# Adapter numbers first, B's loads shared between two issuers, and W_down in three rounded products per chunk

## The chip, the core and the metric

The kernel runs on one core of a Trainium2 chip. The metric is the device time of one execution in microseconds, the median of the runs. Its engines work side by side, each through its own instructions in order: TensorE (PE, with its weight loads PEld), VectorE (DVE), ScalarE (ACT), GpSimd (POOL) and SyncE (SP). Waits between them are on semaphores. DMA transfers are issued by SP and ACT, and, where they gather by an index, by POOL.

## The reference

Two residual layers over x of 32 batches x 32 tokens x 512. The change lies in the first, a gated feed-forward layer with a low-rank adapter for each batch; the second, attention over a paged cache, is untouched.

```python
def lora_add(base, inp, A, B):
    Ab = A[layer_idx][lora_indices]          # one adapter (of 16, rank 16) for each batch
    Bb = B[layer_idx][lora_indices]
    t = jnp.einsum('bri,bni->bnr', Ab, inp)
    return base + jnp.einsum('bor,bnr->bno', Bb, t) * SCALE
gate = lora_add(jnp.einsum('bnh,fh->bnf', x, W_gate), x, A_gate, B_gate)
up = lora_add(jnp.einsum('bnh,fh->bnf', x, W_up), x, A_up, B_up)
act = jax.nn.silu(gate) * up                 # 1376 wide
down = lora_add(jnp.einsum('bnf,hf->bnh', act, W_down), act, A_down, B_down)
x = x + down
```

## The kernel before

`build` (L1582) runs five parts one after the other, each a block that all engines enter and leave together: `ffn_up`, `ffn_down`, `qkv`, `attend` and `project`. The first two are edited.

`ffn_up` (L86) holds tokens along columns (T = 1024, two halves of 512) and walks the 1376 rows of W_gate and W_up in FC = 11 chunks of 125. Values are kept as a rounded fp32r part and the rest ("hi" and "lo"), and a product is three matmuls: hi x hi, hi x lo, lo x hi (`products`, L410). A matrix reaches its turned form by four TensorE transposes into a PSUM bank, an ACT copy that rounds (`hi_of`, `chunk_hi`) and a DVE subtract that keeps the rest (`lo_of`, `chunk_lo`).

What orders its front: ACT issues the four `ids` transfers (each batch's adapter number, spread to 16 partitions), `rank` (the partition's number modulo 16, a constant from memory), `own` (a mask) and then six loads of `rest`, the tails of all adapters' B (L265 to L275). DVE waits for `ids` and `rank` and makes `rows` = 16 x number + rank (L318 to L321). POOL clears `ident`, `wn` and `rest`, waits for `rows`, gathers the rows of A_gate and A_up (eight, L218) and of A_down (`load_ad(2)`, `load_ad(3)`); it then waits for `rest`, A and these two, copies 32 tails into B (L238), issues `load_ad(0)` and `load_ad(1)`, waits for all of B (`b_full`), and only then stages B's first chunk (`stage`, L247). SP loads x, `adapters` (the numbers again, in one partition, from which SP and POOL read registers), W's first two chunks, and, once `adapters` has landed, B of every batch, gate and up: 64 loads whose source address comes from a register (L181 to L187). TensorE turns x, then A, makes the low-rank products, turns the first W chunk, and then needs staged B (`turn(0, BG)`), all of A_down (`turn(0, AD)`) and B again before the first product of the chunk loop (`group(0, 0, 0)`).

`ffn_down` (L503) turns all of W_down and B_down first (15 banks of four transposes, copied out as fp32 by ACT and DVE in alternation, L577 and L600), while DVE makes the position tables as one chain of dependent instructions (`link`, L594 to L636). Then come NY = 8 output blocks of 128 x 512: 11 fp32 products (L679), two adapter products ahead of the last (L676), and for each block DVE adds both parts of the old x (L643, L646), SP stores the sum, ACT rounds it and DVE keeps the rest (L649).

Of the kernel before, what the change touches and what calls it, by code (L numbers as in the profile page):

```python
# [26 lines left out]
P = 128  # L27
# [58 lines left out]
def ffn_up(nc, io, keep):  # L86

    with ExitStack() as ctx:
# [33 lines left out]
        rank = sb("rank", [P, 1])  # L122
# [10 lines left out]
        ids_full, adapters_full, own_full = sem("ids_full"), sem("adapters_full"), sem("own_full")  # L133
        rows_done, rest_full, rest_gathered, ad_zero = sem("rows_done"), sem("rest_full"), sem("rest_gathered"), sem("ad_zero")
# [24 lines left out]

        with nc.Block() as block:  # L160
            @block.sync
            def _(sp):
# [3 lines left out]
                with nc.allow_non_contiguous_dma("the numbers of the adapters"):  # L166
                    sp.dma_start(keep["adapters"][:, :], io["adapter"].rearrange("(o b) -> o b", o=1)).then_inc(adapters_full, 16)
# [13 lines left out]
                for n in range(NG):  # L181
                    numbers = adapter_numbers(sp, keep, n, mybir.EngineType.SP)
                    for j in range(GB):
                        for g, b in enumerate((io["B_gate"], io["B_up"])):
                            sp.dma_start(b_of(GB * n + j)[0:PAD0, g, :],
                                         b[0, bass.ds(numbers[j], 1), 0:FC * PAD0, :]
                                         .rearrange("a (p j) r -> (a p) (j r)", j=FC)).then_inc(b_full, 16)  # L187
# [17 lines left out]
            def _(pool):  # L205
                nc.gpsimd.memset(ident[:, :], 0.0).then_inc(id_zero, 1)
# [55 lines left out]
            def _(a):  # L262
                with nc.allow_non_contiguous_dma("indices and constants"):
# [3 lines left out]
                    a.dma_start(rank[:, :], io["rank_of"]).then_inc(ids_full, 16)  # L267
                    a.dma_start(own[:, :], io["own"]).then_inc(own_full, 16)
                a.wait_ge(rest_zero, 1)
                for g, b in enumerate((io["B_gate"], io["B_up"])):  # L270
                    for first, end in ((PAD0, PAD0 + 16), (PAD0 + 16, FP)):
                        a.dma_start(rest[first:end, :, g, :], b[0, :, FC * first:FC * end, :]
                                    .rearrange("a (p j) r -> p a (j r)", j=FC)).then_inc(rest_full, 16)
                    with nc.allow_non_contiguous_dma("the last row of every adapter"):
                        a.dma_start(rest[FP:FP + 1, :, g, 0:RANK], b[0, :, W_ROWS_TAIL:F, :].rearrange("a f r -> f a r"))\  # L275
                            .then_inc(rest_full, 16)
# [40 lines left out]
            def _(dve):  # L317
                dve.wait_ge(ids_full, 16 * (NG + 1))  # L318
                nc.vector.tensor_scalar(rows[:, :], ids[:, :], float(RANK), rank[:, 0:1], ALU.mult, ALU.add)\
                    .then_inc(rows_done, 1)  # L320
                dve.wait_ge(own_full, 16)  # L321
# [28 lines left out]
                def mask_lora(n):  # L350
                    dve.wait_ge(lora_full, n + 1)
# [151 lines left out]
def ffn_down(nc, io, keep):  # L503

    with ExitStack() as ctx:
        sb = lambda n, s, d=F32: ctx.enter_context(nc.sbuf_tensor(n, s, d))
        sem = lambda n: ctx.enter_context(nc.semaphore(n))
        ident, xh, xl, act, td, tabA, tabB, wdn, bdn, wn, x1_s = (
            keep[k] for k in ("ident", "xh", "xl", "act", "td", "tabA", "tabB", "wdn", "bdn", "wn", "x1_s"))
        x1 = sb("x1", [P, 2, HALF])  # L510
        wdT = sb("wdT", [P, FC, D])
        bdT = sb("bdT", [P, NG, D])
        invf = sb("invf", [P, HD // 2])
# [6 lines left out]
        ang = sb("ang", [P, NT, HD // 2])  # L520
        turns = sb("turns", [P, NT, HD // 2])
# [4 lines left out]
        py = ctx.enter_context(nc.psum_tensor("py", [P, 4, 512], F32))  # L526
# [3 lines left out]
        tp_full = [sem(f"tpd_full{i}") for i in range(2)]  # L530
        tp_done = [sem(f"tpd_done{i}") for i in range(2)]
        y_full, x_sum, x1_done, x1_hi, x1_lo = (sem(n) for n in ("y_full", "x_sum", "x1_done", "x1_hi", "x1_lo"))
        x1_stored = [sem(f"x1_stored{i}") for i in range(2)]
        rope, halves, wq_full = sem("rope"), sem("halves"), sem("wq_full")
        NB = FC + NG
        NY = KD * 2
        ROPE_REDUCED = 5 + NT + 2 + 3 + 1 + 1

        def bank_copy(n):
            bank = tp[:, n % 2, :].rearrange("p (k m) -> p k m", m=P)  # L540
            if n < FC:
                return wdT[:, n, :].rearrange("p (k m) -> p k m", m=P), bank
            return bdT[:, n - FC, :].rearrange("p (m k) -> p k m", k=KD), bank

        with nc.Block() as block:
            @block.sync
            def _(sp):
                sp.dma_start(wn[:, :, :], io["Wq"][0:4 * HD, :].rearrange("(i p) h -> p i h", p=P))\
                    .then_inc(wq_full, 16)
                with nc.allow_non_contiguous_dma("a few indices and weights to all partitions"):  # L550
# [5 lines left out]
                    sp.dma_start(invf[:, :], io["inv_freq"].partition_broadcast(P)).then_inc(small_full, 16)  # L556
                for n in range(NY):
                    sp.wait_ge(x1_done, n + 1)
# [3 lines left out]
                for i in range(2):  # L562
                    sp.wait_ge(x1_stored[i], 16 * NY // 2)

# [1112 lines left out]
```

## Time and profile before

| What | Value |
|---|---|
| Median of 3 runs (range) | 1555.91 us (1555.0 to 1557.13) |
| The profiled execution | 1553.21 us, span 1551.4 us |
| Busy share of the span: PE, PEld | 96%, 83% |
| DVE, ACT, POOL | 58%, 46%, 31% |
| Mean granted TensorE clock | 0.986 |

The span runs from the first to the last instruction of the profiled execution; a little under 2 us of its time lie around it. Times in the rows are microseconds from the span's start unless marked ns. A row `DVE a L1 <- PE b L2` says that the instruction of line 1 waited for that of line 2.
### The profile page before, as it was taken

The page shows a single profiled execution, that of the slowest core. Times are in us where ns is not written, and L with a number is a line of the kernel's source. Part 1 is how long each engine was busy: PE and PEld are TensorE (multiplying, and loading weights), DVE is VectorE, ACT ScalarE, POOL GpSimd, SP SyncE. Part 2 cuts the span into 40 slices and gives each one's busy share as a digit, 9 for nine tenths or more (in the row PEclk, how much of TensorE's full clock was granted, in tenths as well). Part 3 has the DMA queues.
Part 4 walks back from the last instruction along what each step waited for, and adds up shares of the span by engine and source line. Part 5 has one row for each costly group of instructions (what it writes and reads, how often), then busy time and mean ns, then how long its engine had stood idle before and what let it go on. Part 6 is the DMA issues. An engine that isn't in the chain of part 4 may idle for free. (4 is left out here: it accounts for less than half of the span.)

```text
span 1551.4 us, 27424 instructions
## 1 busy us (share of the span) xinstructions
PE 1483.5 (96%) x8888; PEld 1280.6 (83%) x8888; DVE 894.2 (58%) x2351; ACT 719.6 (46%) x1853; POOL 484.0 (31%) x896
## 2 busy tenths in 40 slices
PE   3599999998999999998999999999999999999999
PEld 3488887545888888886999999999999999978887
DVE  2222222523666666753888788788788888733333
ACT  2211111102444445852666666666666666633332
POOL 4500000001333333313555555555555555100000
PEclk9799999999999999998999999999999999999999
DMA  8401003103565665575555555555555555583431
GB/s 223 128 27 36 32 14 106 39 28 95 178 189 176 184 190 174 174 247 202 177 191 190 191 191 191 191 191 191 191 190 191 189 192 209 175 283 111 136 109 55
DMA packets 170552, 239.55 MB, mean 154 GB/s; under 512 B 19293, under 2 KB 112637, under 8 KB 169278
## 3 DMA queue, kind: packets, MB, share of 16 engines
q1 hardware_dynamic: 148900, 165.31, 33.9%
q0 software_dynamic: 19648, 72.03, 13.7%
q10 hardware_dynamic: 1882, 0.67, 0.3%
q8 instruction: 65, 1.06, 0.3%
q14 instruction: 57, 0.47, 0.1%
HBM read 179.24 MB, written 58.72 MB: 153 GB/s over the span
## 5 line engine op out<-in xcount | busy, mean ns | idle before, releaser
L1432 PE MATMUL pS<-kg,qb 128*128 128x288 f32 (+1 forms) x1024 | 282.1, 399 | 8.1 <-PEq L780 4.7
L1325 ACT ACTIVATE pr<-pr,nmax 128x544 f32<-128x544 f32 x256 | 191.7, 749 | 211.1 <-DVE nmax L1382 211.1
L1455 PEld LDWEIGHTS pO<-pT,vg 128*128 128x128 f32 x2048 | 268.7, 192 | 13.1 <-ACT pT L1334 0.3
L1455 PE MATMUL pO<-pT,vg 128*128 128x128 f32 x2048 | 270.1, 275 | 0.2 <-ACT oo L1342 0.2
L1382 DVE CUSTOM_DVE_ANT_0 pr<-pS,mask,rstd_b 128x544 f32<-128x544 f32 x256 | 200.6, 784 | 75.7 <-PE pS L1432 71.9
L1151 POOL COPY kg<-kc 128x256 f32 x512 | 189.4, 421 | 121.3 <-PE pS L1432 87.9
L1432 PEld LDWEIGHTS pS<-kg,qb 128*128 128x128 f32 x1024 | 176.8, 193 | 38.8 <-issue 5.8
L1061 POOL TENSOR_TENSOR rr<-kg 128x512 f32<-128x512 f32 x80 | 103.3, 1292 | 196.3 <-DVE kg L1017 196.3
L1441 PE MATMUL pP<-ident,pr 128*128 128x128 f32 x1024 | 160.7, 280 | 0.0
L1133 PE MATMUL pp<-wTh_q,xh 128*128 (+1 forms) x384 | 157.6, 410 | 1.4 <-DVE wTl_q L959 1.4
L1135 PE MATMUL pp<-wTh_q,xl 128*128 (+1 forms) x384 | 150.4, 392 | 0.0
L1134 PE MATMUL pp<-wTl_q,xh 128*128 (+1 forms) x384 | 150.1, 391 | 0.0
L1334 ACT ACTIVATE pT<-pP 128x512 f32<-128x512 f32 x256 | 148.1, 578 | 0.0
L1294 POOL DMA_INDIRECT vg<-in_L_cond_v_cache_dram,row x128 | 124.5, 973 | 57.3 <-issue 31.2
L1395 DVE TENSOR_SCALAR pr<-pr,inv 128x512 f32<-128x512 f32 x256 | 133.1, 520 | 0.0
L926 ACT ACTIVATE kg<-pp 128x512 f32<-128x512 f32 x80 | 47.9, 599 | 142.5 <-PE pp L1135 142.5
L1014 DVE TENSOR_TENSOR kg<-pp,kc 128x512 f32<-128x512 f32 x80 | 55.3, 692 | 97.0 <-ACT kg L926 96.9
L1441 PEld LDWEIGHTS pP<-ident,pr 128*128 128x128 f32 x1024 | 108.4, 141 | 0.7 <-issue 0.4
L1569 PE MATMUL acc<-wh,oh 128*128 128x512 f32 x256 | 100.6, 393 | 3.3 <-DVE ol L1553 3.3
L1574 PE MATMUL acc<-wl,oh 128*128 128x512 f32 x256 | 100.9, 394 | 0.0
L1575 PE MATMUL acc<-wh,ol 128*128 128x512 f32 x256 | 100.4, 392 | 0.0
L1403 DVE TENSOR_TENSOR pTn<-pN,pTn 32x128 fp32r<-32x128 f32 x256 | 74.0, 289 | 44.8 <-ACT pTn L1333 39.9
(192 smaller groups left out, 2615.9 us busy)
## 6 DMA issues: line engine op xcount, KB each, us to landing
q_s<-qvo SPq DMA_DIRECT2D x64, 256.0 KB, 2.4
qb<-q_s SPq DMA_DIRECT2D x64, 256.0 KB, 4.3
o_s<-oo SPq DMA_DIRECT2D x32, 512.0 KB, 5.3
vn<-v_s SPq DMA_DIRECT2D x192, 64.0 KB, 2.7
on<-in_L_cond_Wo_dram SPq DMA_DIRECT2D x16, 512.0 KB, 4.7
wo_s<-wo SPq DMA_DIRECT2D x16, 512.0 KB, 3.6
kn<-in_L_cond_k_cache_dram SPq DMA_DIRECT2D x16, 512.0 KB, 4.5
v_s<-qvo SPq DMA_DIRECT2D x16, 512.0 KB, 3.1
```

Source lines behind the costliest of these rows:

```text
L1133: nc.tensor.matmul(pp[:, t % NP, :], xh[:, k, at], h, start=(k == 0), stop=False)
L1134: nc.tensor.matmul(pp[:, t % NP, :], xh[:, k, at], l, start=False, stop=False)
L1135: mm = nc.tensor.matmul(pp[:, t % NP, :], xl[:, k, at], h, start=False, stop=(k == KD - 1))
L1151: return nc.gpsimd.tensor_copy(kg[:, n].rearrange("p h s -> p (h s)"), keep["kc"][:, bass.ds(number, 1)].rearrange("p o h s -> p (o h s)"))
L1294: pool.indirect_dma_start(out=vg[i][:, c, :], out_offset=None, in_=io["v_rows"], in_offset=bass.IndirectOffsetOnAxis(ap=row[:, i, c:c + 1] ...
L1325: nc.scalar.activation(pr[:, k % 4, 0:NKEY], pr[:, k % 4, 0:NKEY], ACT.Exp, bias=nmax[:, i:i + 1], scale=-1.0, accum_out=total[:, i:i + 1] ...
L1334: nc.scalar.activation(pT[:, i, :], pP[i][:, :], ACT.Copy).then_inc(pt_done, 1)
L1382: nc.vector.tensor_tensor_reduce(out=pr[:, k % 4, 0:NKEY], in0=pS_keys, in1=mask[:, m % 2, :], scale=rstd[:, m % 2, k % HK:k % HK + 1], sc ...
L1395: nc.vector.tensor_scalar(pr[:, k % 4, 0:L], pr[:, k % 4, 0:L], inv[:, i:i + 1], None, ALU.mult)\
L1432: mm = nc.tensor.matmul(pS_keys[:, keys], qb[h // HH][:, h % HH, :], kg[m % 2][:, first_page:end_page, h, :], start=True, stop=True)
L1441: nc.tensor.transpose(pP[i][:, P * c:P * (c + 1)], pr[:, k % 4, P * c:P * (c + 1)], ident[:, :])
L1455: nc.tensor.matmul(out, vg[m % 2][:, c, HD * h:HD * (h + 1)], pT[:, i, P * c:P * (c + 1)], start=(c == 0), stop=False)
```

## The change

In `ffn_up`, `rank` is no longer loaded: POOL counts the partitions (an iota, its first instruction) and DVE takes the number modulo 16. `adapters` moves from SP's queue, where it stood behind x, to ACT's, behind the four `ids`. The six loads of `rest` move from ACT to SP, ahead of B. SP issues B for 24 of the 32 batches; ACT issues the last eight, one batch after each rounding of A. DVE waits for `own` only where it first uses it.

In `ffn_down`, W_down is no longer turned ahead and its products are three fp32r matmuls. The work goes in NSTEP = 22 steps: for each half of the output rows (two blocks of 128), 11 chunks; a step turns two 128 x 128 pieces of W_down, rounds them and the chunk of `act` (ACT: `hi_of`; DVE: rest of W_down and of the first half; POOL: rest of the second half) and makes the 12 matmuls of four output blocks, which stay in four PSUM banks. Three buffers (NS) hold the parts of three steps. The last two steps of a half run block by block, with the adapter products between them, and end in `y_full`. B_down's turns lie in steps 4 to 7, the position chain is cut into pieces behind DVE's steps, and POOL adds the old x's two parts ahead of time. The small loads are issued ahead of Wq's.

```diff
@@ ffn_up @@
-        rank = sb("rank", [P, 1])
+        rank = sb("rank", [P, NG], I32)
...
+        def load_b(eng, batch, number):
+            for g, b in enumerate((io["B_gate"], io["B_up"])):
+                eng.dma_start(b_of(batch)[0:PAD0, g, :], b[0, bass.ds(number, 1), 0:FC * PAD0, :]
+                              .rearrange("a (p j) r -> (a p) (j r)", j=FC)).then_inc(b_full, 16)
...
-                with nc.allow_non_contiguous_dma("the numbers of the adapters"):
-                    sp.dma_start(keep["adapters"][:, :], io["adapter"].rearrange("(o b) -> o b", o=1)).then_inc(adapters_full, 16)
...
                 sp.wait_ge(adapters_full, 16)
-                for n in range(NG):
+                sp.wait_ge(rest_zero, 1)
+                for g, b in enumerate((io["B_gate"], io["B_up"])):
+                    for first, end in ((PAD0, PAD0 + 16), (PAD0 + 16, FP)):
+                        sp.dma_start(rest[first:end, :, g, :], b[0, :, FC * first:FC * end, :]
+                                     .rearrange("a (p j) r -> p a (j r)", j=FC)).then_inc(rest_full, 16)
...
+                for n in range(NG - 1):
                     numbers = adapter_numbers(sp, keep, n, mybir.EngineType.SP)
                     for j in range(GB):
...
+                        load_b(sp, GB * n + j, numbers[j])
...
+                nc.gpsimd.iota(rank[:, :], pattern=[[0, NG]], base=0, channel_multiplier=1).then_inc(rank_ready, 1)
+                pool.wait_ge(rank_ready, 1)
...
-                    a.dma_start(rank[:, :], io["rank_of"]).then_inc(ids_full, 16)
+                    a.dma_start(keep["adapters"][:, :], io["adapter"].rearrange("(o b) -> o b", o=1)).then_inc(adapters_full, 16)
...
+                a.wait_ge(adapters_full, 16)
+                last = adapter_numbers(a, keep, NG - 1, mybir.EngineType.Activation)
                 for n in range(NA):
                     hi_of(aTh[n], NX + n)
+                    load_b(a, GB * (NG - 1) + n, last[n])
...
-                dve.wait_ge(ids_full, 16 * (NG + 1))
-                nc.vector.tensor_scalar(rows[:, :], ids[:, :], float(RANK), rank[:, 0:1], ALU.mult, ALU.add)\
-                    .then_inc(rows_done, 1)
-                dve.wait_ge(own_full, 16)
+                dve.wait_ge(rank_ready, 1)
+                nc.vector.tensor_scalar(rank[:, :], rank[:, :], RANK - 1, None, ALU.bitwise_and).then_inc(rank_done, 1)
+                dve.wait_ge(rank_done, 1)
+                dve.wait_ge(ids_full, 16 * NG)
+                nc.vector.scalar_tensor_tensor(out=rows[:, :], in0=ids[:, :], scalar=float(RANK), in1=rank[:, :],
+                                               op0=ALU.mult, op1=ALU.add).then_inc(rows_done, 1)
@@ ffn_down @@
+        NS = 3
...
+        def slot_free(eng, s):
+
+            q = s - NS
+            if q < 0:
+                return
+            if q % FC >= FC - 2:
+                eng.wait_ge(y_full, 4 * (q // FC + 1))
+            else:
+                eng.wait_ge(step_done, (FC - 2) * (q // FC) + q % FC + 1)
...
+                def lo_of_act(s):
+                    pool.wait_ge(act_hi, 2 * s + 1)
+                    nc.gpsimd.tensor_tensor(acl[:, s % NS, 1, :], act[:, s % FC, half(1)],
+                                            ach[:, s % NS, 1, :].bitcast(F32), ALU.subtract).then_inc(act_lo1, 1)
...
+                for s in range(2, NSTEP):
+                    lo_of_act(s)
+                    if s in (5, 6, 7, 8):
+                        old_x(s - 5)
+                    if s in (16, 17, 18, 19):
+                        old_x(s - 12)
...
+                def hi_of(s):
+                    slot_free(a, s)
+                    for h in (1, 0):
+                        nc.scalar.activation(ach[:, s % NS, h, :], act[:, s % FC, half(h)], ACT.Copy).then_inc(act_hi, 1)
+                    a.wait_ge(wd_turned, s + 1)
+                    nc.scalar.activation(wdh[:, s % NS, :, :], tp[:, s % 2, 0:2 * P].rearrange("p (k m) -> p k m", m=P),
+                                         ACT.Copy).then_inc(wd_hi, 1)
...
+                def lo_of(s):
+                    dve.wait_ge(act_hi, 2 * s + 2)
+                    nc.vector.tensor_tensor(acl[:, s % NS, 0, :], act[:, s % FC, half(0)],
+                                            ach[:, s % NS, 0, :].bitcast(F32), ALU.subtract).then_inc(act_lo0, 1)
+                    dve.wait_ge(wd_hi, s + 1)
+                    nc.vector.tensor_tensor(wdl[:, s % NS, :, :], tp[:, s % 2, 0:2 * P].rearrange("p (k m) -> p k m", m=P),
+                                            wdh[:, s % NS, :, :].bitcast(F32), ALU.subtract).then_inc(wd_lo, 1)
...
+                    if s == 2:
+                        positions()
...
+                def products(n, s):
+                    i, h = block_of(n)
+                    m, at, out = i % 2, s % NS, py[:, bank_of(n), :]
+                    wh, wl = wdh[:, at, m, :], wdl[:, at, m, :]
+                    nc.tensor.matmul(out, wh, ach[:, at, h, :], start=(s % FC == 0), stop=False)
+                    nc.tensor.matmul(out, wh, acl[:, at, h, :], start=False, stop=False)
+                    return nc.tensor.matmul(out, wl, ach[:, at, h, :], start=False, stop=(s % FC == FC - 1))
...
+                for s in range(NSTEP):
+                    c, first = s % FC, 4 * (s // FC)
...
+                    ready(s)
...
+                    if c < FC - 2:
+                        for n in range(4):
+                            mm = products(first + n, s)
+                            if n == 1:
+                                turn(s + 2)
+                        mm.then_inc(step_done, 1)
+                        if BDS <= s < BDS + NG:
+                            turn_b(s - BDS)
+                        continue
+                    ready(s + 1)
+                    pe.wait_ge(bd_done, NG)
+                    for n in range(4):
+                        products(first + n, s)
+                        adapters(first + n)
+                        products(first + n, s + 1).then_inc(y_full, 1)
+                        if n in (1, 2) and s + 1 + n < NSTEP:
+                            turn(s + 1 + n)
```

## Rows read from the trace of the kernel before

**Rows 1.** Busy time by stage: stretch, us, each engine's, PEclk, DMA share, GB/s
```profile
core 0: us, PE busy (x) PEld busy (x) DVE busy (x) ACT busy (x) POOL busy (x), PEclk, DMA share, GB/s
54.00:60.00 6.00, 0.00 (x0) 0.00 (x0) 0.00 (x0) 0.00 (x0) 4.17 (x9) 0.50 0.70 181
...
270.00:275.00 5.00, 4.77 (x24) 3.95 (x24) 2.08 (x3) 1.71 (x4) 1.52 (x6) 0.67 0.70 206
...
300.00:364.00 64.00, 64.00 (x165) 30.98 (x163) 15.30 (x23) 4.41 (x7) 0.00 (x0) 1.00 0.08 29
```

**Rows 2.** Waits of the first 130 us: in total, times, longest
```profile
DVE rows L319 <- DMA rank<-rank_of: 18.0, 1, 18.0
PE tp_a L451 <- POOL kc L254: 17.7, 1, 17.7
POOL kc L218 <- DVE rows L319: 10.9, 1, 10.9
POOL kc L254 <- DMA kg<-in_L_cond_B_up_dram: 7.3, 1, 7.3
```

**Rows 3.** Timeline of POOL, first 130 us: start, us, line, operation [idle before]
```profile
19.12 1.10 POOL L218 DMA_INDIRECT kc<-in_L_cond_A_gate_dram,rows  x1 [10.93 <-DVE rows L319]
...
57.61 0.94 POOL L223 DMA_INDIRECT kc<-in_L_cond_A_down_dram,rows  x1 [0.17 <-issue]
65.81 0.55 POOL L254 COPY kc<-bg 128x448 f32<-128x448 f32 x1 [7.26 <-DMA kg<-in_L_cond_B_up_dram]
```

**Rows 4.** Timeline of SP's queue, first and last of B's 64 loads
```profile
11.52 0.58 SPq L185 DMA_DIRECT2D bg<-in_L_cond_B_gate_dram  x1
...
60.23 0.40 SPq L185 DMA_DIRECT2D kg<-in_L_cond_B_up_dram  x1
```

**Rows 5.** DMA issues by line: count, size, median us to landing (front; W_down stage)
```profile
kc<-in_L_cond_A_down_dram,rows POOLq DMA_INDIRECT x3, 7.2
...
own<-own_of ACTq DMA_DIRECT2D x1, 8.0 KB, 12.9
...
invf<-inv_freq SPq DMA_DIRECT2D x1, 32.0 KB, 12.1
```

**Rows 6.** The tile adapters: ns min/median/max, first to last start in us
```profile
L81 SPq TENSOR_LOAD <-adapters x4: 522/526/722, 10.6 to 52.3; - x4
```

**Rows 7.** Timeline of TensorE around the front, the chunk loop's end and W_down
```profile
66.60 1.76 PE L451 MATMUL tp_a<-ident,kc 128*128 128x128 f32 x7 [17.74 <-POOL kc L254]
...
69.96 0.78 PE L413 MATMUL pg<-xh,wTh 128*128 128x512 f32 x1
70.53 0.63 PE L414 MATMUL pg<-xl,wTh 128*128 128x512 f32 x1
70.96 0.63 PE L415 MATMUL pg<-xh,wTl 128*128 128x512 f32 x1
...
251.95 0.39 PE L413 MATMUL pu<-xh,wTh 128*128 128x512 f32 x1
...
253.99 0.28 PE L413 MATMUL pu<-lh,bTh 128*128 128x256 f32 x1
...
268.78 1.22 PE L664 MATMUL tp_d<-ident,bg 128*128 128x128 f32 x8 [1.79 <-PEq L160]
...
281.81 8.85 PE L679 MATMUL py<-kc,wdT 128*128 128x512 f32 x20 [1.16 <-ACT bdT L580]
...
301.67 9.60 PE L679 MATMUL py<-kc,wdT 128*128 128x512 f32 x22
311.11 1.03 PE L676 MATMUL py<-kg,bdT 128*128 128x256 f32 x4
```

**Rows 8.** The tile x in W_down: ns min/median/max, first to last start in us
```profile
L643 DVE TENSOR_TENSOR x<-py,xh x8: 684/692/693, 300.9 to 364.6; 128x512 f32<-128x512 f32 x8
...
L588 ACT ACTIVATE xh<-x x8: 629/629/632, 302.4 to 366.0; 128x512 fp32r<-128x512 f32 x8
```

**Rows 9.** Groups by line: busy us, mean ns of one, idle before
```profile
L1061 POOL TENSOR_TENSOR rr<-kg 128x512 f32<-128x512 f32 x80 | 103.3, 1292 | 196.3 <-DVE kg L1017 196.3
...
L347 DVE TENSOR_TENSOR ll<-kg,lh 128x512 fp32r<-128x512 f32 x4 | 3.6, 907 | 0.0
```

More of the change, by code:

```diff
@@ L180, in _ @@
                 sp.wait_ge(adapters_full, 16)
-                for n in range(NG):
+                sp.wait_ge(rest_zero, 1)
[3 more added lines that the diff above has]
+                                     .rearrange("a (p j) r -> p a (j r)", j=FC)).then_inc(rest_full, 16)
+                    with nc.allow_non_contiguous_dma("the last row of every adapter"):
+                        sp.dma_start(rest[FP:FP + 1, :, g, 0:RANK], b[0, :, W_ROWS_TAIL:F, :].rearrange("a f r -> f a r"))\
+                            .then_inc(rest_full, 16)
+                for n in range(NG - 1):
                     numbers = adapter_numbers(sp, keep, n, mybir.EngineType.SP)
                     for j in range(GB):
[L184 to L187, printed above, removed]
+                        load_b(sp, GB * n + j, numbers[j])
                 for c in range(2, FC):
@@ L507, in ffn_down @@
         sem = lambda n: ctx.enter_context(nc.semaphore(n))
[L508 to L511, printed above, removed]
+        ident, xh, xl, act, td, tabA, tabB, wdn, bdn, wn, x1_s, early = (
+            keep[k] for k in ("ident", "xh", "xl", "act", "td", "tabA", "tabB", "wdn", "bdn", "wn", "x1_s", "early"))
+        NS = 3
+        NXS = 4
+        wdh = sb("wdh", [P, NS, 2, P], F32R)
+        wdl = sb("wdl", [P, NS, 2, P], F32R)
+        ach = sb("ach", [P, NS, 2, HALF], F32R)
+        acl = sb("acl", [P, NS, 2, HALF], F32R)
         bdT = sb("bdT", [P, NG, D])
+        x1 = early[:, T:T + NXS * HALF].rearrange("p (n t) -> p n t", t=HALF)
+        ang, turns = (early[:, T + NXS * HALF + 512 * i:T + NXS * HALF + 512 * (i + 1)]
+                      .rearrange("p (t d) -> p t d", t=NT) for i in range(2))
         invf = sb("invf", [P, HD // 2])
@@ new lines, in tables @@
+                def tables(z, first):
+                    cos_t, sin_t = ((tabA[:, z, :, 0:hh], absa, wqk[:, z, 0:hh]), (tabB[:, z, :, 0:hh], ang, wneg[:, z, hh:HD])) \
+                        if first else ((tabA[:, z, :, hh:HD], absa, wqk[:, z, hh:HD]), (tabB[:, z, :, hh:HD], ang, wqk[:, z, 0:hh]))
+                    for dst, trig, w in (cos_t, sin_t):
+                        link(nc.vector.tensor_tensor(dst, trig[:, :, :], w.unsqueeze(1).to_broadcast([P, NT, hh]), ALU.mult))
+                for s in range(2):
+                    lo_of(s)
@@ new lines, in _ @@
+                for s in range(NSTEP):
+                    if s % FC == FC - 1:
+                        first = 4 * (s // FC)
+                        new_x(first)
+                        new_x(first + 1)
+                        x1_lo_of(first)
+                        new_x(first + 2)
+                        x1_lo_of(first + 1)
+                        if s + 2 < NSTEP:
+                            lo_of(s + 2)
+                        new_x(first + 3)
+                        x1_lo_of(first + 2)
+                        x1_lo_of(first + 3)
+                    elif s + 2 < NSTEP:
+                        lo_of(s + 2)
+                    if s == 2:
+                        positions()
+                    if 3 <= s <= 6:
+                        angles(2 * s - 6)
+                        angles(2 * s - 5)
+                    if s == 7:
+                        whole_turns()
+                    if s in (8, 9, 11):
+                        less_turns(two_pi_parts()[min(s - 8, 2)])
+                    if s == 12:
+                        size_of_angles()
+                    if s == 15:
+                        sines()
+                    if 16 <= s <= 19:
+                        tables((s - 16) // 2, s % 2 == 0)
@@ L665, in _ @@
[L665 to L681 removed]
+                        src = bdn[:, k, P * g:P * (g + 1)]
```

231 lines of the change are left out of this document (121 added, 110 removed).

## The prediction

> **What bounds the kernel now.** I read the busy time by stage first, then the waits of the first 130 us, then the POOL, SP and TensorE rows around the largest wait, and last the W_down stage. TensorE is busy almost everywhere, so only stages count in which it stands still or works longer than its products need. There are two, and the change edits both.
>
> The front: TensorE is idle from 48.9 us (66.60 less 17.7), when its early work ends, to 66.60; in 54 to 60 us it has no instruction at all and its granted clock is at the lower level (0.50, 1.2 GHz) [rows 1]. That 17.7 us wait is for POOL's staging copy, which itself waits 7.3 us for the last load of B [rows 2]. But POOL is no free resource ahead of that: it issues its first gather at 19.12, only after the row numbers, which wait 18.0 us for the small `rank` transfer, and it ends its last A_down issue at 57.61 + 0.94 = 58.55 [rows 2, 3]. B's 64 loads leave SP between 11.52 and 60.63 [rows 4]. So two chains end close together: SP's loads (65.81 with landing) and POOL's (58.55, then 6 to 7 us of landing).
>
> W_down: from 268.78 [rows 7] to 364.6, when the last sum starts [rows 8]. First W_down is turned whole, then eight output blocks follow with TensorE busy all the time [rows 1]. A block is 11 fp32 products in 9.44 us (301.67 to 311.11), 0.858 us each, two records per product [rows 7], and two adapter products.
>
> **W_down's products in rounded parts.** Each of the 88 fp32 products becomes three fp32r products of the same 128x512 shape. The kernel runs this form already: nine of them take 251.95 to 253.99, 0.227 us each [rows 7]. 264 x 0.227 = 59.8 us against 88 x 0.858 = 75.5 us. The 16 adapter products stay fp32: eight blocks from 281.81 [rows 7] to 364.6 [rows 8] are 10.35 us each, less 9.44 leaves 0.9 for two, 16 x 0.45 = 7.2 us. The 44 + 16 turns stay too, now between products. Eight take 1.22 us at the head of the stage, 0.15 each with start and end [rows 7], and a stream must be below that; I take 0.10, so 6.0 us (bounds 5 to 9).
>
> The old stage spent 13.0 us on turning before its first product, paced by the copies of ACT and DVE. The new one starts after one step's lead: ACT rounds two 512 column halves at 0.63 each and a half-width part of W_down (about 0.4), then DVE subtracts (about 0.7 for its last part with the hand-over) [rows 8], 2.4 us. Sum: 2.4 + 59.8 + 7.2 + 6.0 = 75.4 us.
>
> Two additions. In 270 to 275 us the granted clock is 0.67 on average [rows 1], that is 3.3 us at the lower level, after TensorE had waited 1.79 us [rows 7]. It will wait at least as long here, and now products lie in that stretch, not turns that wait for copies: half of 3.3, 1.7 us. Second, at the seam of the two halves three buffers hold the last two steps until all four blocks are summed; walking the order of ACT and DVE there gives 0.1 to 0.5 us of wait. 77.4 us against 95.8, **18.4 us gained**. At the end, one of DVE's two sums per block has moved to POOL ahead of time, so the last block reaches its store 0.69 us earlier [rows 8]. Together 19.1 us.
>
> That rests on feeders that keep up with a step of 12 x 0.227 + 2 x 0.10 = 2.9 us. ACT: 0.63 + 0.63 + 0.4 = 1.7, with an adapter copy in four steps 2.8. DVE: 0.69 + 0.4, with tables 2.5. POOL: one subtract, 1.29 as in the next stage [rows 9]; in eight steps also the old x, 2.6. All fit, and the buffers let a step be made two steps ahead. DVE's position chain now stands in its order at the third step and waits for the small loads, whose last, invf, lands 12.1 us after issue [rows 5], about 15.5 us into the stage; the subtract queued behind it is wanted at about 18 us, so at most 0.5 us is lost.
>
> One shared resource could spoil this. DVE's subtract of two SBUF tiles took 907 ns on average while POOL copied [rows 9], against 692 for the same shape alone [rows 8]: the two slow each other. The Trainium skill, "SBUF — State Buffer", section "Who interferes with whom", says that a DVE instruction with two SBUF inputs and a GpSimd instruction that reads SBUF exclude each other for a whole instruction. By that rule (the 907 ns agree) the steps with tables and old x hold the port for 2.6 + 0.69 + 1.4 = 4.7 us of a 2.9 us step; a rival below prices it.
>
> **The front.** Row numbers now need only `ids`; `rank` is counted by POOL (one iota ahead of the identity) and masked by DVE. When `ids` land is not in a row. They are issued ahead of `rank` on the same queue, so no later than 17.97; `adapters`, one small transfer, allows SP its first number load at 10.6 [rows 6], a bound from below. `own`, right behind, takes 12.9 us [rows 5], so the queue is slow; I take the middle, 14.3, 3.7 us earlier (0 to 7.4). POOL's chain from first gather to last A_down issue then moves whole: 58.55 to 54.9, last issue start 53.9. A_down lands a median 7.2 us after issue [rows 5] where B's loads ran beside it; those will be nearly through, so 5.5: 59.4. From the first turn at 66.60 to the first product at 69.96 are 3.36 us [rows 7], of which the B turns (about 0.9) are done earlier: first product at 61.9, 8.1 us sooner. TensorE now restarts in two pieces, so more of the first products fall at the lower level, 0.43 each (70.53 to 70.96 [rows 7]): some four more, minus 0.8. **7.3 us gained** (0 to 12).
>
> What moves past what: SP loses `adapters` and gets six loads of B's tail ahead of B; ACT gets `adapters` behind four `ids`, and 16 loads of B between its eight roundings of A. A pair of loads costs SP about 1 us, so ACT's roundings come every 1.7 us, not 0.9; the lora products behind them wait, but end near 48 to 50 us, under the cover of the wait for A_down. SP's own 48 loads start later: `adapters` now lands with `ids` (14.3, not 10.6), six tail loads at the old average of 49.1/64 = 0.77 us are 4.6, and 48 x 0.77 is 36.9: 56 us, landed by 58 to 61, as first product 62 to 65. So SP's chain is just level with POOL's if the old average holds, and earlier if its slow first third was the crowd of W and A loads.
>
> **Sum.** The profiled execution is 1553.2 us; 19.1 + 7.3 = 26.4 gives 1526.8. The median of the runs, 1555.9, lies 2.7 above that execution, so 1529.5 is forecast as median.
>
> **Rivals.**
> 1. B stays the bound. `adapters` lands near 18, SP starts B near 23, and the front gains 0 to 4 us: 1532 to 1537. For it: SP's old average, and `adapters` behind four element-wise transfers. Against: a quarter of B has its own issuer. The Trainium skill, "DMA: Bandwidth & Descriptors", section "Issuing engines are not separate DMA queues", says that a second issuer saves issue time alone, the 16 engines being shared; by that rule the gain ends where those are full, and 0.70 of them were busy in 54 to 60 us [rows 1], so it agrees only in part.
> 2. The small transfers come through quickly, row numbers by 11 us, and A and A_down land with less beside them: front 11 to 14 us, 1522 to 1526.
> 3. Port and feeders stretch W_down's steps. Excess 1.8 us in four steps and 0.7 in four, 10 us without the two-step lead, which absorbs some 4: 4 to 10 us lost, 1533 to 1539.
> 4. Slower: TensorE waits a little in every step and the clock stays at the lower level through the stage. Products at 0.43 cost 264 x 0.20 = 53 us more and the adapters and turns 13: 26.4, less the 1.7 already counted, turns into a loss of 38, 1594. It decides once some 130 products run at 0.43. Against it: the old stage's products began at 281.81 after a wait of 1.16 us [rows 7] and ran at the full level from there on [rows 1].
> 5. The change doesn't gain in W_down because a step costs the feeders 4.2 us or more: within 0.2%.
>
> **How the numbers follow.** Forecast 0.55 (1524 to 1533); rival 1 0.20; rival 2 0.10; rival 3 0.09; rival 4 0.04; rival 5 0.02. Range 1521 to 1539, which leaves out rivals 4 and 5 and the far ends. A measurement of this kernel tells about 0.2% (3 us) from no change; faster 0.94, same 0.02, slower 0.04.
>
> **What would show it.** In the profile after: fp32r products of W_down 0.227 apart and the stage about 19 us shorter from first turn to last sum; a granted clock below 1 only in its first 5 us; POOL's first gather near 15.4 and last A_down issue near 55; the first product of the chunks near 62, released by A_down (by a B load, were rival 1 true). Wrong would be: waits of TensorE on POOL or ACT in many steps, a clock of 0.50 inside the stage, or first gathers still near 19.

## The result and the profile after

| | Before | After |
|---|---|---|
| Median of 7 runs (range) | 1555.91 us (1554.6 to 1557.13) | 1550.56 us (1549.93 to 1552.05) |
| The profiled execution, its span | 1553.21 us, 1551.4 us | 1552.05 us, 1550.3 us |
| Mean granted TensorE clock | 0.986 | 0.981 |
| First product of the chunks | 69.96 us | 70.97 us |
| W_down, first turn to last sum | 268.78 to 364.56 us | 270.60 to 361.81 us |
| First product of the next stage | 373.92 us | 370.88 us |

The ratio is 0.997 (0.996 to 0.998): 5.3 us faster, where 26.4 were forecast and 1521 was the low end, 1539 the high end of the range. The front gave nothing: its first product came 1.0 us later, not 8.1 sooner. W_down's stage took 91.2 us, not 77.4. The two profiled executions lie only 1.2 us apart, inside the scatter of the runs, so sums below are made within one trace, and kernels are compared by their medians.

The busy time of the changed kernel by stage (stretch, us, busy time and instructions of each engine, granted clock, DMA share, GB/s), to be held against [rows 1]:

```profile
core 0: us, PE busy (x) PEld busy (x) DVE busy (x) ACT busy (x) POOL busy (x), PEclk, DMA share, GB/s
54.00:60.00 6.00, 0.00 (x0) 0.00 (x0) 0.00 (x0) 0.00 (x0) 5.62 (x14) 0.53 0.59 131
60.00:66.00 6.00, 1.11 (x4) 0.71 (x4) 0.69 (x1) 0.60 (x1) 2.88 (x7) 0.50 0.83 267
66.00:72.00 6.00, 3.01 (x11) 2.45 (x12) 1.08 (x2) 0.60 (x1) 0.74 (x2) 0.50 0.13 51
72.00:78.00 6.00, 6.00 (x27) 4.98 (x26) 0.74 (x2) 1.05 (x2) 0.00 (x0) 0.76 0.01 3
268.00:275.00 7.00, 3.05 (x12) 2.17 (x11) 4.66 (x8) 3.76 (x8) 3.68 (x3) 0.84 0.02 0
275.00:300.00 25.00, 25.00 (x114) 20.50 (x113) 16.73 (x27) 12.14 (x23) 18.10 (x19) 0.91 0.15 50
300.00:330.00 30.00, 28.00 (x129) 22.31 (x128) 21.62 (x32) 15.46 (x32) 11.09 (x9) 1.00 0.09 36
330.00:364.00 34.00, 26.40 (x110) 20.57 (x108) 26.70 (x31) 10.25 (x20) 15.75 (x10) 0.95 0.08 31
364.00:375.00 11.00, 8.03 (x26) 6.25 (x27) 2.83 (x5) 2.39 (x4) 0.48 (x4) 0.54 0.67 217
```

TensorE still stands idle from 54 to 60 us, and for two thirds of 60 to 72, at a granted clock of 0.50 to 0.53. In W_down from 300 us on, where it was busy in every microsecond before [rows 1], it now has gaps: 28.0 of 30 us and 26.4 of 34. Of the stretches behind the front, the clock is below 1 in 268 to 300, 330 to 364 and 364 to 375.

**The front.** POOL's timeline of the changed kernel, which answers to [rows 3]:

```profile
14.16 1.11 POOL L229 DMA_INDIRECT kc<-in_L_cond_A_gate_dram,rows  x1 [5.74 <-DVE rows L328]
...
25.59 0.95 POOL L234 DMA_INDIRECT kg<-in_L_cond_A_down_dram,rows  x1 [0.17 <-issue]
42.60 13.86 POOL L249 COPY bg<-kc 32x352 f32 x28 [16.06 <-issue]
...
59.79 0.94 POOL L234 DMA_INDIRECT kc<-in_L_cond_A_down_dram,rows  x1 [0.17 <-issue]
60.78 0.55 POOL L265 COPY kc<-bg 128x448 f32<-128x448 f32 x1
```

The first gather goes at 14.16, 5.0 us sooner than at 19.12; that edit did what it says. But the copies of B's tails begin at 42.60 after an idle time of 16.06 us (before: 40.47, shown further down), and with them A_down's last gather moves to 59.79 (57.61 before). The staging at 60.78 no longer waits for B. SP's queue shows where the tails went, their six loads (grouped two, one, two, one), the first load of B, and the load that follows B's last:

```profile
12.35 0.79 SPq L188 DMA_DIRECT2D kc<-in_L_cond_B_gate_dram  x2
...
13.85 6.42 SPq L188 DMA_DIRECT2D kc<-in_L_cond_B_up_dram  x2
20.31 5.30 SPq L191 DMA_DIRECT2D kc<-in_L_cond_B_up_dram  x1
26.88 0.37 SPq L163 DMA_DIRECT2D bg<-in_L_cond_B_gate_dram  x1
...
58.47 0.36 SPq L180 DMA_DIRECT2D wn<-in_L_cond_W_gate_dram  x1
```

Six loads take 13.3 us to issue, and B starts at 26.88 where it started at 11.52 [rows 4]. By the trace's semaphore events the last tail lands at 41.54 us (31.39 before). TensorE at the end of the front, against [rows 7]:

```profile
61.57 1.11 PE L461 MATMUL tp_a<-ident,kc 128*128 128x128 f32 x4 [12.03 <-POOL kc L265]
68.97 0.92 PE L461 MATMUL tp_a<-ident,kc 128*128 128x128 f32 x3 [6.28 <-DMA kc<-in_L_cond_A_down_dram,rows]
...
70.97 0.76 PE L423 MATMUL pg<-xh,wTh 128*128 128x512 f32 x1
71.53 0.63 PE L424 MATMUL pg<-xl,wTh 128*128 128x512 f32 x1
```

It turns B at 61.57, five microseconds sooner than before, and then waits 6.28 us for A_down; the first products run 0.43 us apart (71.53 less the next start, 71.96).

**W_down.** TensorE at the stage's head and at three of its waits (start, us, line, operation, idle before and what ended it):

```profile
270.60 0.73 PE L775 MATMUL tp_d<-ident,bg 128*128 128x128 f32 x4 [1.78 <-PEq L166]
273.49 0.79 PE L797 MATMUL py<-ach,wdh 128*128 128x512 f32 x1 [2.16 <-DVE wdl L683]
...
306.58 0.47 PE L797 MATMUL py<-ach,wdh 128*128 128x512 f32 x1 [1.13 <-DVE wdl L683]
...
345.00 0.50 PE L797 MATMUL py<-ach,wdh 128*128 128x512 f32 x1 [1.78 <-DVE wdl L683]
...
350.81 0.47 PE L797 MATMUL py<-ach,wdh 128*128 128x512 f32 x1 [2.53 <-DVE wdl L683]
...
351.81 1.91 PE L805 MATMUL py<-kg,bdT 128*128 128x256 f32 x4
```

All these waits are for DVE's `wdl`, the last thing that a step needs. Taken from start to start, what exceeds the 0.23 us between two products adds up to 1.29, 0.13, 0.91, 0.28, 1.15, 1.95 and 2.70, together 8.4 us, ahead of steps 9, 12, 13, 14, 18, 19 and 20. After the longest the adapter products at 351.81 take 1.91 us for four records where the next four, at full level, take 1.02. DVE's and POOL's instructions in the stage (count, busy us, mean ns):

```profile
L680 DVE TENSOR_TENSOR acl<-kc,ach 128x512 fp32r<-128x512 f32 x22 | 28.7, 1305 | 12.7 <-ACT ach L636 12.4
L683 DVE TENSOR_TENSOR wdl<-tp_d,wdh 128x256 fp32r<-128x256 f32 x22 | 9.1, 413 | 5.0 <-ACT wdh L638 5.0
...
L708 DVE TENSOR_SCALAR kg<-invf,pos 128x64 f32<-128x64 f32 x8 | 5.2, 646 | 0.1
...
L728 DVE TENSOR_TENSOR qb<-small 128x512 f32<-128x512 f32 x1 | 1.7, 1667 | 0.0
...
L729 DVE TENSOR_SCALAR qb<-qb 128x512 f32<-128x512 f32 x1 | 1.4, 1407 | 0.0
...
L603 POOL TENSOR_TENSOR acl<-kc,ach 128x512 fp32r<-128x512 f32 x22 | 32.2, 1469 | 63.5 <-ACT ach L636 63.3
```

DVE's subtract of two SBUF tiles takes 1305 ns on average where [rows 8] shows 692 for that shape; the table step of L728 takes 1667. `wdl`, of the same operation, reads PSUM and one SBUF tile and has 413, for 256 columns. POOL's subtract takes 1469 where [rows 9] has 1292. The same trace has the subtract both ways, beside POOL's last two and just behind them (POOL's first, then DVE's):

```profile
342.34 3.41 POOL L603 TENSOR_TENSOR acl<-kc,ach 128x512 fp32r<-128x512 f32 x2
...
342.96 1.65 DVE L680 TENSOR_TENSOR acl<-kc,ach 128x512 fp32r<-128x512 f32 x1
...
347.06 0.69 DVE L680 TENSOR_TENSOR acl<-kc,ach 128x512 fp32r<-128x512 f32 x1
```

With POOL at work it takes 1.65 us, with POOL done (at 345.75) 0.69.

### The profile page after: what moved, and what is told of

Its sections match the earlier page's. It is cut to its first block and busy times, and to the rows that moved or that the text cites. A ratio compares the mean times of both kernels' runs of the same rounds, so it can differ in the third digit from the quotient of the medians.

```text
span 1550.3 us, 27766 instructions
## 1 busy us (share of the span) xinstructions
PE 1476.5 (95%) x8976; PEld 1301.2 (84%) x8976; DVE 926.6 (60%) x2381; ACT 750.4 (48%) x1915; POOL 530.1 (34%) x927
## 5 line engine op out<-in xcount | busy, mean ns | idle before, releaser
L1609 PEld LDWEIGHTS pO<-pT,vg 128*128 128x128 f32 x2048 | 268.6, 192 | 13.3 <-ACT pT L1488 0.3
```

The lines of the kernel that those rows point to most:

```text
L1609: nc.tensor.matmul(out, vg[m % 2][:, c, HD * h:HD * (h + 1)], pT[:, i, P * c:P * (c + 1)], start=(c == 0), stop=False)
```

## The experiments

Each ran in alternation with the kernel before on the same chip, in three sets (its medians: 1555.29, 1556.73 and 1556.89 us); ratios are to that.

**The two halves alone.** The diff ahead of the prediction without its `ffn_down` part, and without its `ffn_up` part.

> Front edits alone, W_down as before. Theory 1 (POOL's order is the bound: the 32 tail copies start when the last of B's tails lands, A_down's last two gathers come behind them): first product of the chunks about 1 us later than before and some 1.3 us more of the products at the lower clock level, so 1557 to 1559 us against 1555.9. Rival (the forecast's step, the earlier row numbers move the whole chain): 7 us gained, 1548 to 1549.

> W_down in rounded parts alone, front as before. By the trace of the changed kernel the stage takes 91.2 us from first turn to last sum against 95.8, the hand-over to the next stage 0.3 less, and some 1.7 us are given back there at the lower clock level: 3 to 6 us gained, 1550 to 1553. Rival (the forecast's sum holds and the front eats it): 17 to 19 us gained, 1537 to 1539.

Front alone: 1555.5 us, ratio 1.0001 (0.9992 to 1.0011), no difference. W_down alone: 1548.8 us, 0.996 (0.9946 to 0.9974), 6.5 us faster, a little more than the 3 to 6 that I expected. So the whole gain is W_down's, and the forecast's step for the front fails by itself, with nothing from the other half. The loss of 1 to 3 us that I expected of the front was not seen either: in this run its first product comes at 70.28, 0.3 us behind 69.96.

**Is it POOL that makes DVE slow, or DVE's own chain?** The changed kernel with the subtract of all 1024 columns of `act` on DVE; POOL keeps the old x.

```diff
-                    nc.vector.tensor_tensor(acl[:, s % NS, 0, :], act[:, s % FC, half(0)],
-                                            ach[:, s % NS, 0, :].bitcast(F32), ALU.subtract).then_inc(act_lo0, 1)
+                    nc.vector.tensor_tensor(acl[:, s % NS, :, :].rearrange("p h t -> p (h t)"), act[:, s % FC, :],
+                                            ach[:, s % NS, :, :].rearrange("p h t -> p (h t)").bitcast(F32), ALU.subtract)
+                        .then_inc(act_lo0, 1)
...
-                    lo_of_act(s)
```

> The changed kernel, with the subtract of both halves of act made by DVE in one instruction of 1024 columns and POOL left with the old x alone. Theory P (DVE and POOL hold each other up when both read SBUF): the subtract takes 1.30 to 1.40 us for 1024 columns where it took 1.31 for 512, the table products return to 0.69, the 8.4 us of TensorE's waits in the stage fall to 2 or less and the second stretch at the lower clock goes: 8 to 10 us gained on the changed kernel, 1540 to 1543. Rival C (the position chain in DVE's order is itself too long, whatever POOL does): DVE now has 0.6 us more per step of its own, waits stay at 6 us or more in the steps with sines and tables: 1548 to 1552.

1544.8 us, 0.993 (0.9917 to 0.9943), 5 to 6 us faster than the changed kernel (1550.6; 0.9964 in a run of its own, below). DVE's groups in this kernel's stage:

```profile
L669 DVE TENSOR_TENSOR acl<-kc,ach 128x1024 fp32r<-128x1024 f32 x22 | 29.9, 1361 | 15.9 <-ACT ach L625 15.6
L673 DVE TENSOR_TENSOR wdl<-tp_d,wdh 128x256 fp32r<-128x256 f32 x22 | 9.2, 417 | 4.2 <-ACT wdh L627 4.2
...
L698 DVE TENSOR_SCALAR kg<-invf,pos 128x64 f32<-128x64 f32 x8 | 2.0, 250 | 0.1
...
L718 DVE TENSOR_TENSOR qb<-small 128x512 f32<-128x512 f32 x1 | 0.7, 693 | 0.0
...
L719 DVE TENSOR_SCALAR qb<-qb 128x512 f32<-128x512 f32 x1 | 0.4, 429 | 0.0
```

Twice the columns take 1361 ns where half of them took 1305, and the steps of the position chain are back from 646, 1667 and 1407 ns to 250, 693 and 429. DVE has more work of its own and is done sooner: theory P, not C. TensorE's waits, start to start 4.1 us where they were 8.4, have left the steps with tables, but for 0.5 us; those at the seam of the two halves stay (3.6 us):

```profile
306.22 0.47 PE L786 MATMUL py<-ach,wdh 128*128 128x512 f32 x1 [0.94 <-DVE wdl L673]
...
319.86 0.50 PE L786 MATMUL py<-ach,wdh 128*128 128x512 f32 x1 [0.91 <-DVE wdl L673]
...
324.43 0.50 PE L786 MATMUL py<-ach,wdh 128*128 128x512 f32 x1 [1.27 <-DVE wdl L673]
...
345.98 0.47 PE L786 MATMUL py<-ach,wdh 128*128 128x512 f32 x1 [0.29 <-DVE wdl L673]
```

The stage takes 84.7 us (270.65 to 355.35) and has its second stretch at the lower clock no more. P's "2 us or less" and 1540 to 1543 were too hopeful: the seam was another cause.

**The seam.** On top of that, B_down's turns in steps 2 to 5, and only the last step of a half made block by block.

```diff
-        BDS = 4
+        BDS = 2
...
-            if q % FC >= FC - 2:
+            if q % FC == FC - 1:
...
-                    if c < FC - 2:
+                    if c < FC - 1:
```

> The run with the whole subtract on DVE (1544.8 us; TensorE waits left in the stage: 1.1 us before step 9, 1.1 and 1.4 before steps 12 and 13, 0.5 before the last), with B_down's turns two steps earlier (steps 2 to 5) and only the last step of a half, not the last two, made block by block, so that the buffer of the step before the last comes free at its own end. Theory B (the seam's waits come from three buffers, of which two are held until all four blocks are summed, and from B_down's copies standing in ACT's order ahead of step 10): the waits before 9, 12 and 13 fall from 3.6 us to 1 or less: 1541.5 to 1543. Rival O (the order of the sums and roundings on ACT and DVE at the seam sets them, not the buffers): blocks now follow one another in 1.6 us instead of 2.25, the sums queue up and the waits at 12 and 13 stay at 2 us or more: 1543.5 to 1546.

1541.4 us, 0.9899 (0.9885 to 0.9913). The wait before step 9 is gone and that before step 12 falls from 1.1 to 0.45 us; that before step 13 stays at 1.45. The 1.9 us left lie between what theory B (1 or less) and rival O (2 or more) gave. So buffers and B_down's copies, which this run does not tell apart, made about half of the seam's 3.6 us; for step 13 the order of sums on DVE may be the cause, which no run shows. The stage takes 82.3 us.

**What ends the front.** The changed kernel with the tails' six loads back on ACT's queue behind `own`; then the same with all of B on SP.

```diff
@@ sync @@
-                sp.wait_ge(rest_zero, 1)
-                for g, b in enumerate((io["B_gate"], io["B_up"])):
...
@@ scalar, behind own @@
+                a.wait_ge(rest_zero, 1)
+                for g, b in enumerate((io["B_gate"], io["B_up"])):
...
```

> The changed kernel, with the six loads of B's tails back on ACT's queue, where they were before. Theory 1: the tails land near 31 us as before, POOL's copies then start when A_down's first two gathers have landed (39.4 us in the changed kernel), at 40.4 and not at 42.6, and the first product comes about 2 us earlier, released by A_down: 1548 to 1549. Rival Q (the 16 shared DMA engines are full until 48 us, and what goes ahead delays the rest): B starts on SP at 12 to 13 us and takes the engines from A and A_down, whose landing moves from 39.4 to 42 or later; front the same or later, 1550.5 to 1553.

1545.5 us, 0.9943 (0.9929 to 0.9956), 3 to 5 us faster than the changed kernel (by the ratios, by the medians). POOL and TensorE:

```profile
17.67 1.11 POOL L221 DMA_INDIRECT kc<-in_L_cond_A_gate_dram,rows  x1 [9.24 <-DVE rows L328]
...
40.07 13.82 POOL L241 COPY bg<-kc 32x352 f32 x28 [10.03 <-issue]
...
57.22 0.94 POOL L226 DMA_INDIRECT kc<-in_L_cond_A_down_dram,rows  x1 [0.17 <-issue]
...
63.47 0.92 PE L461 MATMUL tp_a<-ident,kc 128*128 128x128 f32 x3 [3.36 <-DMA kc<-in_L_cond_A_down_dram,rows]
...
65.48 0.77 PE L423 MATMUL pg<-xh,wTh 128*128 128x512 f32 x1
```

The copies start 2.5 us earlier, as theory 1 says, released by A_down's first gathers (landed at 38.97 by the semaphore events). A itself lands at 33.27, where the changed kernel has 33.40 though its gathers left 3.5 us sooner: with the tails on ACT's queue again `ids` land at 16.48, not at 12.97, and the first gather leaves at 17.67. But the first product comes 5.5 us earlier, not 2: the last gather took 6.3 us from issue to TensorE's start, where it took 9.2 in the changed kernel. The extra 3 us look like lighter traffic beside the gathers. In the changed kernel B was no part of it, as it had landed at 59.90; but W's third chunk, two loads of 250 KB behind B on SP's queue, left at 58.47 and 58.88, beside A_down's last two gathers, and its last packet ended at 68.0. Here that chunk left at 51.94 and 52.35 and was through by 57.8. In the next run, where B is under way until 66.9, the last gather landed 8.1 us after its issue. No run moves W's third chunk alone. Rival Q's delay of A was not seen.

```diff
-                for n in range(NG - 1):
+                for n in range(NG):
...
-                    load_b(a, GB * (NG - 1) + n, last[n])
```

> The run with B's tails on ACT's queue (1545.5 us; B landed at 53.4, A_down at 63.4, first product at 65.5), with all 64 loads of B on SP as before the change. Theory S (sharing the issues is what took B off the end of the front): SP's last load leaves near 60, B lands near 65 and its staging releases TensorE at about 66, first product at 69 to 70: 4 to 5 us lost, 1549 to 1551. Rival (the 16 shared engines were the limit, who issues doesn't matter): B still lands by 57, first product within 1 us of 65.5: 1545 to 1546.

1550.1 us, 0.9957 (0.9944 to 0.997): 2 us lost again by the ratios, whose intervals overlap, 4.6 by the medians. The traces decide. Staging waits for B:

```profile
57.09 0.94 POOL L226 DMA_INDIRECT kc<-in_L_cond_A_down_dram,rows  x1 [0.17 <-issue]
66.91 0.56 POOL L257 COPY kc<-bg 128x448 f32<-128x448 f32 x1 [8.88 <-DMA kg<-in_L_cond_B_up_dram]
```

B lands at 66.9 where it landed at 53.4, and the first product comes at 71.06, not at 65.48. Sharing the issues took 13 us off B, and without it the front has no gain: this part of the change was right, and hidden by the place of the tails.

**POOL's copies.** With the tails on ACT's queue, ACT and DVE make the 32 copies, 16 each, between their low-rank steps, and POOL issues `load_ad(0)` and `load_ad(1)` as soon as A is turned.

```diff
@@ gpsimd @@
-                        nc.gpsimd.tensor_copy(b_of(GB * n + j)[PAD0:P, :, :].rearrange("p g x -> p (g x)"),
-                                              rest[PAD0:P, bass.ds(numbers[j], 1), :, :].rearrange("p a g x -> p (a g x)"))
...
+                pool.wait_ge(ad_full, 16 * NG)
+                pool.wait_ge(rest_gathered, B)
@@ scalar, behind each rounding of lx; on DVE behind each lora_lo @@
+                    tails(adapter_numbers(a, keep, 2 * n, mybir.EngineType.Activation, GB // 2), GB * n, "ACT")
```

> The run with B's tails on ACT's queue (1545.5 us), and POOL's 32 tail copies made by ACT and DVE, half each, between their low-rank steps; POOL issues A_down's last two gathers as soon as A is turned. Theory 1 (POOL's 15.6 us of copies between A's turn and these gathers set the front's end): the gathers are issued by 44, landed by about 52, B lands at 53.4 as in that run, staging starts then and the first product comes at 57 to 58 where it came at 65.5: 7 to 8 us gained, 1537.5 to 1539. Rival (the copies only change place): register loads and copies on ACT and DVE hold up the low-rank chain, which ended near 50, to 58 or later, first product at 62 or later: 1542 to 1546.

1542.2 us, 0.9909 (0.9896 to 0.9922), 3 to 5 us faster than the run before it, not 7 to 8:

```profile
41.90 0.94 POOL L235 DMA_INDIRECT kc<-in_L_cond_A_down_dram,rows  x1 [0.17 <-issue]
59.43 0.56 POOL L255 COPY kc<-bg 128x448 f32<-128x448 f32 x1 [16.59 <-DMA bg<-in_L_cond_B_up_dram]
```

The gathers are issued 15 us sooner and land at 53.45; the copies end at 53.3 and hold nobody up (they follow one another 0.28 us apart on DVE, 0.41 on ACT, 0.49 on POOL). But B lands at 59.3 and not at 53.4: the bound passed from A_down to B, and the first product came at 63.58. Likely, but not isolated, B is late because these gathers now go beside it.

**All together, and the volume ahead of B.** The diffs of the subtract, the seam, the tails and the copies in one kernel, run twice; the changed kernel again beside it; and, on top of all, W's second chunk behind B.

> All edits of these runs together: tails on ACT's queue, tail copies on ACT and DVE, whole subtract on DVE, B_down's turns earlier, one step block by block. If front and W_down are independent the gains add: about 8 us of W_down's two edits and 12 to 13 of the front's two against the changed kernel's 1550.6, so 1529 to 1531. If the rivals of the two runs before are right, 1536 to 1541.

> The run with all edits once more, beside the one with W's second chunk behind B: 1531 to 1533.

1532.5 us, 0.9846 (0.9834 to 0.9859), and 1533.7 us, 0.9856 (0.9839 to 0.9873), in the second run. Against the changed kernel the gains add by the medians (9.2 us of W_down's two edits and 8.4 of the front's two alone, 17 to 18 together) and fall 0 to 3 us short by the ratios. The expected 1529 to 1531 was missed because it took the front's two edits at 12 to 13 us, with the 7 to 8 that the run on POOL's copies did not give.

> The changed kernel as it is, beside the two runs with all edits: 0.996 to 0.998 of the kernel before, 17 to 19 us above the run with all edits.

1551.2 us, 0.9964 (0.9951 to 0.9978), beside it.

```diff
-                for c in range(2):
-                    load_w(c)
+                load_w(0)
                 sp.wait_ge(adapters_full, 16)
...
-                for c in range(2, FC):
+                for c in range(1, FC):
```

> The run with all edits, and W's second chunk (two loads of 250 KB, needed only after the first products) loaded behind B and not ahead of it. Theory Q (in the first 50 us the shared DMA engines are the limit: their mean busy share is 0.9 to 1.0 from 8 to 56 us, so what goes ahead of A, the tails and B delays them by its volume): 0.5 MB less at about 250 GB/s is 2 us, first product at 60 where it came at 62.3, TensorE then released by B still: 1.5 to 2.5 us gained on the run with all edits. Rival (SP's issue pace of about 0.97 us for a pair of B's loads sets B's end): B lands within 0.5 us of 58 and the time stays.

1529.8 us, 0.9826 (0.9811 to 0.9841), the fastest of all: 27 us faster than before, 21 faster than the changed kernel. That is 3 to 5 us below the two runs with all edits, where 1.5 to 2.5 were expected. Staging still waits for B, but starts at 54.36, where the two runs with all edits have 58.13 and 59.25:

```profile
54.36 0.55 POOL L254 COPY kc<-bg 128x448 f32<-128x448 f32 x1 [13.64 <-DMA bg<-in_L_cond_B_up_dram]
```

SP's last load of B leaves at 47.69 instead of 55.17 and 55.45. Half a megabyte less ahead of it was worth 4 to 5 us, more than its 2 us of volume: the time that SP's loads take to leave depends on what else is under way, and not on SP alone. A_down's first two gathers did not gain by it (landed at 40.58; 39.15 and 40.55 in the two runs with all edits).

## Why the prediction was wrong, point by point

Of the 21 us missing from the 26.4, about a third is the front's (7.3 forecast, nothing found alone) and about two thirds W_down's (its stage took 13.8 us more than forecast).

**Row numbers need only `ids`: right.** The first gather was put at 15.4 and came at 14.16. The time itself was a guess, the middle between two bounds, and the 5.0 us are not the counted `rank` alone: in the five traces with the tails on SP's queue `ids` land at 13.0 to 13.5 and the first gather leaves at 14.2 to 14.7; in the six with the tails on ACT's queue it is 15.6 to 17.0 and 16.8 to 18.1. So the counted `rank` is worth 1 to 2 us, and clearing ACT's queue the rest, a term that the forecast does not have.

**"POOL's chain then moves whole": the step that failed in the front.** The chain is not rigid. Between the gathers and the copies lie two arrivals, B's tails and A_down's first two gathers, and the copies start at the later one. A_down's landed at 39.38 before and at 39.39 after, though issued 5.0 us sooner; A's at 34.47 and 33.40. The row behind [rows 3] that a reader should ask for is the idle time before the first copy, in the kernel before:

```profile
40.47 13.82 POOL L238 COPY bg<-kc 32x352 f32 x28 [8.98 <-issue]
```

A chain with such a gap in it moves by nothing until the thing that ends the gap moves.

**"Six tail loads ... are 4.6" us: a mis-sized term.** They took 13.3 us on SP, where ACT needed 4.9 us for them before, and land 10 us later than before. The average over all of B's loads hid a slow part: in the kernel before the first 12 of them took 17.4 us (11.52 to 28.88), 1.45 each. Why two of the six took 6.42 us and one of 1 KB took 5.30 stays open. I put them on SP's chain alone and never asked who waits for their landing: POOL's copies do. That cost the 2.1 us by which the copies came later.

**"So 5.5" for A_down's landing: mis-sized.** 59.79 to 68.97 is 9.2 us. That B would be nearly through came true (59.90); what the forecast left out is W's third chunk, which follows B on SP's queue. It came down to 6.3 in the run where that chunk left before the gathers.

**Sharing B's issues: right in its mechanism,** as the run with all of B on SP shows (B at 66.9 against 53.4). The Trainium skill, "DMA: Bandwidth & Descriptors", section "Issuing engines are not separate DMA queues", holds that the 16 engines are shared whoever issues, and that a second issuer saves only time on the sequencer, usually a small one. The runs agree that the engines are shared (W's second chunk, behind B, took 4 to 5 us off B's end without any issuer more) and that issue time is saved: SP's last load of B left at 51.52, and at 61.94 with all 64 on SP. Here that was most of the 13 us, and not small.

**W_down's 264 products: right in pitch, 0.230 us where 0.227 was taken.** Of the 13.8 us between 77.4 and 91.2:

| Term | Forecast | Measured |
|---|---|---|
| Lead before the first product | 2.4 | 2.9 (270.60 to 273.49) |
| Products, adapter products, turns | 73.0 | 75.7 (what the other rows leave) |
| Products at the lower clock | 1.7 | 4.2 (2.6 at the head, 1.6 after the wait at 350.81) |
| Waits within the stage | 0.3 | 8.4 |

**"All fit" was the step that failed in W_down.** It took DVE's durations from rows in which POOL stood still. Rival 3 named the cause and priced it right, 4 to 10 us of loss, at a chance of 0.09: without POOL's subtract the stage took 6.5 us less. It should have been the forecast: the sum behind it, 4.7 us of one port in a step of 2.9, was worked out, and [rows 9] held the 907 ns that bear it out. The absorption by a lead of two steps was guessed; it held in the first set of four such steps, where TensorE does not wait, and not in the second (steps 18 to 20, 5.8 us). The forecast's own signs of being wrong looked for waits on POOL or ACT; these are on DVE. The Trainium skill, "SBUF — State Buffer", section "Who interferes with whom", says that a DVE instruction with two SBUF inputs contends with a GpSimd instruction that reads SBUF, that `tensor_scalar` can contend too, and that one with at most one SBUF input outside the two-port modes does not. The rows agree in all three: 1305 for 692, L729 1407 for 429, and `wdl`, from PSUM, 413 with POOL busy and 417 without. But the two do not exclude each other for a whole instruction, as the prediction has it: from 330.69 to 335.81 POOL's instructions start 1.7 us apart, with one such instruction of DVE to each, where 1.29 and 0.69 one behind the other make 1.98. Two such pairs still make 3.4 us in a step of 2.9.

**The seam's "0.1 to 0.5 us": mis-sized,** 2.6 us (1.29 before step 9 and 1.32 before steps 12 to 14). With the table steps' 5.8 that is the 8.4. The run with the edited seam shows its cause for about half.

**The clock.** Behind the wait of 2.16 us at the stage's head the first products run at the lower level until 279.2, which costs 2.6 us where 1.7 were taken; behind the wait of 2.53 us it costs 1.6, for which nothing was taken. And the gain at the stage's end is partly given back: the last sum comes 2.75 us earlier, but the next stage's first nine products, 370.88 to 374.88, run at 0.43 apart, where before they ran at the full level from 373.92 on. The granted clock from 364 to 375 is 0.54, and was 0.84. The first turn in the next stage's loop is 1.0 us earlier (375.73 against 376.77). The forecast has no term for this.

**Rivals 1, 2, 4 and 5.** B was not the bound of the changed kernel, so rival 1's place is wrong; the front's gain, none, is at the low end of its 0 to 4 us. The row numbers did not come by 11 us (2). No stage ran at the lower level throughout (4), and W_down gained (5); that rival's "within 0.2%" was wrongly summed besides, as it leaves out the front's forecast 7.3 us.

## What to carry to other kernels

Before you move a chain as a whole, list the idle times within it and what ends each; a transfer issued sooner need not land sooner. Take a feeder's duration from a row where its neighbours on the same port are at work, and where a port's sum exceeds the step, let that be the forecast. When a change's parts cancel each other, undo them one by one: here the sharing of B was worth 13 us of landing, and the place of six loads hid it.

## What the runs showed that I had not expected

A gather of A_down issued 5.0 us sooner landed at the same time, 39.4 us. Over all thirteen traces, the kernel before among them, it is issued between 25.6 and 30.7 us and lands between 38.3 and 40.6, without following its issue. What sets its landing stays open. Six loads of 1 to 176 KB held an issuing queue for 13.3 us, two of them 6.42 us together and one of 1 KB 5.30. And 0.5 MB moved from ahead of B to behind it brought B's end forward by 4 to 5 us, some twice what its volume over the measured 250 GB/s makes.
